# Moving the maximum shift and the centre term from VectorE to TensorE, and a quarter of x from GpSimd to VectorE

### Which function is being tuned?

```python
gf = concat([broadcast(center), neigh - center], -1)      # per order, then 4 orders mixed
x16 = x.astype(float16).astype(float32)
qh = x16.reshape(B * N, k, nheads, headdim)
scores = einsum('bihd,bjhd->bhij', qh, qh) / sqrt(headdim)
attn = softmax(scores, -1)
out = einsum('bhij,bjhd->bihd', attn, qh).reshape(B * N, k, total)
fused = out @ W_lin.T + b_lin
...
h = einsum('oc,bnkc->bonk', W_conv, g)
h = lrelu(instance_norm(h, (2, 3)))
feats = h.max(-1)
```

### What does the change do?

Five things are done together.

- VectorE's subtraction of the maximum is gone; TensorE does it in every step, with a bfloat16 maximum and a bfloat16 negative identity.
- The addition of z is gone. z is made transposed (points on partitions), goes through DRAM, and is read as 21 further rows of the value tile; 21 constant rows (a point indicator) are appended to the transposed weights, so the product contracts over 105 rows and not 84.
- Statistics and second maximum read the product in PSUM.
- GpSimd forms x for three batches, VectorE for the fourth (in all steps but the first of a pass).
- The bias enters z as a matmul with a row of ones.

```diff
+        value_dram = ... (HEADS + 1, SW, BH * OUTS[PASSES[q][1]])
-        mx = sb("mx", [128, 2, BH * HEADS], F32)
+        mx = sb("mx", [128, 2, BH * HEADS], BF16)
-        atT = sb("atT", [COLS, 2, BH * ROWS], F32)
+        atT = sb("atT", [COLS + SPAN, 2, BH * ROWS], F32)
-        val = sb("val", [COLS, SLOTS, BH * 64], F32)
+        val = sb("val", [COLS + SPAN, SLOTS, BH * 64], F32)
...
+            for k in range(2):
+                pool.dma_start(atT[COLS:COLS + SPAN, k, :], d["c_points"])
+            for q in range(len(PASSES)):
+                pool.dma_start(value_dram[q][HEADS, N:N + 16, :], d["c_zero"][:, 0:w])
...
-                src = window(sx[:, 0, :], G * t, [[SW, BH], [1, G], [1, K]])
+                nb = BH if t == 0 else BH - 1
+                src = window(sx[:, 0, :], G * t, [[SW, nb], [1, G], [1, K]])
...
-                    nc.scalar.activation(z[:, par, g, 0:N], bank[7][:, :], ACT.Identity, bias=bias[l][:, 0:1])
+                    nc.scalar.copy(zT[:, g, :], bank[7][:, :])
+                    nc.scalar.dma_start(rows.rearrange("(a p) c -> p a c", p=128), ...)
...
             def shift(p, t, k):
-                if not on_tensor(p, t):
-                    return
                 pe.wait_ge(S["mx_done"], s + 1)
                 nc.tensor.matmul(bank[k][:, 0:BH * COLS], neg_ident[0:ROWS, :], spread(mx[0:ROWS, k, :], SPAN), ...)
...
+            def form_x(p, t, k):            # VectorE
+                freed(dve, STEPS * p + t, "sc_ready")
+                b = BH - 1
+                v.tensor_tensor(xq[:, k, ROWS * b:ROWS * BH]..., window(Sx[p % 2][:, b, :], ...),
+                                window(Frep[p % 2][:, b, :], ...), ALU.subtract)
...
-            def lower(p, t, k):
-                v.tensor_tensor(score_columns(k), score_columns(k), spread(heads(mx[0:ROWS, k, :]), SPAN), ALU.subtract)
-            def output_add(p, t, k):
-                v.tensor_tensor(by_point(ys[:, k, 0:w], l), by_point(bank[Y_BANK[k]][:, 0:w], l), window(z...), ALU.add)
...
             def step(p, t, k):              # VectorE
+                form_x(p, t + 1, 1 - k)
                 behind(score_max, p, t, k)
                 if not late:
                     behind(exp_sum, p, t - 2, k)
-                behind(output_add, p, t - 5, 1 - k)
                 if not late:
                     behind(exp_factor, p, t - 2, k)
-                behind(lower, p, t, k)
                 behind(output_stats, p, t - 5, 1 - k)
                 behind(output_max, p, t - 5, 1 - k)
```

More of the change, by code:

```diff
@@ L88, in constants @@
         "c_edge": all_rows(edge3),
+        "c_points": np.tile(np.pad(ind, ((0, SPAN - G), (0, 0))), (1, BH)).astype(np.float32),
+        "c_zero": np.zeros((16, BH * max(OUTS)), np.float32),
         "c_headmask": ((q[:, None] % C) // 8 == np.arange(HEADS)).astype(np.float32),
@@ L117, in build @@
         perm_dram = nc.dram_tensor("perm_scratch", (NT * BH, 128, M * N), F16, kind="Internal").ap()
-        value_dram = [nc.dram_tensor(f"value_scratch{q}", (HEADS, SW, BH * OUTS[PASSES[q][1]]), F32, kind="Internal").ap()
+        value_dram = [nc.dram_tensor(f"value_scratch{q}", (HEADS + 1, SW, BH * OUTS[PASSES[q][1]]), F32, kind="Internal").ap()
                       for q in range(len(PASSES))]
@@ L136, in build @@
         wdif = [sb(f"wdif{l}", [128, BH * OUTS[l]], F32) for l in range(2)]
-        bias = [sb(f"bias{l}", [128, 1], F32) for l in range(2)]
+        bias = [sb(f"bias{l}", [1, 128], F32) for l in range(2)]
+        ones = sb("ones", [1, 128], F32)
         eps_col = sb("eps_col", [128, 1], F32)
@@ L145, in build @@
         ymax = sb("ymax", [128, 4, NPAD], F32)
-        z = sb("z", [128, 2, 2, NPAD], F32)
+        zT = sb("zT", [128, 2, 512], F32)
         cen16 = sb("cen16", [128, N], F16)
@@ L161, in build @@
         xq = sb("xq", [128, 2, (BH - 1) * ROWS + 128], F16)
-        neg_ident = sb("neg_ident", [128, 128], F32)
-        mx = sb("mx", [128, 2, BH * HEADS], F32)
+        neg_ident = sb("neg_ident", [128, 128], BF16)
+        mx = sb("mx", [128, 2, BH * HEADS], BF16)
         ex = sb("ex", [128, 2, BH * COLS], F32)
@@ L167, in build @@
         at = sb("at", [128, 2, BH * COLS], F32)
-        atT = sb("atT", [COLS, 2, BH * ROWS], F32)
+        atT = sb("atT", [COLS + SPAN, 2, BH * ROWS], F32)
         wlin = [at[0:64, l, 0:256] for l in range(2)]
         wconvT = [atT[0:64, l, 0:128] for l in range(2)]
-        val = sb("val", [COLS, SLOTS, BH * 64], F32)
-        ys = sb("ys", [128, 2, 2 * ROWS], F32)
+        val = sb("val", [COLS + SPAN, SLOTS, BH * 64], F32)
+        chunk_words = sb("chunk_words", [128, 192], F32)
         SET = 2 * BH * HEADS * SW + 2 * BH * SW + 2 * BH * NPAD
@@ L219, in build @@
         scales = sb("scales", [128, 6], F32)
-        chunks = ys[:, 0, 0:128].bitcast(BF16).rearrange("p (c j) -> p c j", c=4)
-        chunks_h = ys[:, 0, 128:192].bitcast(BF16).rearrange("p (c j) -> p c j", c=4)
+        chunks = chunk_words[:, 0:128].bitcast(BF16).rearrange("p (c j) -> p c j", c=4)
+        chunks_h = chunk_words[:, 128:192].bitcast(BF16).rearrange("p (c j) -> p c j", c=4)
         split_rows = ex[0:2 * B * NT, :, :].rearrange("p a b -> p (a b)")[:, 0:256].rearrange("p (a n) -> p a n", a=2)
@@ L266, in build @@
             "cen_done z_psum z_ready unit_psum unit_sb unit_dve unit_out0 unit_out1 first_out0 first_out1 first_out2 first_out3 first_out4 value_in0 value_in1 value_in2 value_in3 "
-            "x_main edge_done x_ready sc_ready mx_done shifted lowered e_ready sum_done r_ready a_ready aT_psum aT_sb "
-            "y_psum ys_done ymax_done "
+            "x_main edge_done x_ready x_last sc_ready mx_done shifted e_ready sum_done r_ready a_ready aT_psum aT_sb "
+            "y_psum ymax_done z_pad z_out0 z_out1 "
             "var_ready std_ready "
@@ L321, in past, with windows_read @@
                 eng.wait_ge(S[name], each * STEPS * (q - 1))
+        def windows_read(eng, q):
+            past(eng, q, "x_ready")
+            if q >= 2:
+                eng.wait_ge(S["x_last"], (STEPS - 1) * (q - 1))
         H0 = CMP - 2 * B
@@ L329, in build, with z_rounds @@
         AFTER = 16
+        def z_rounds(q, g):
+            return sum(l >= g for _, l in PASSES[:q])
         def features(u, l):
@@ L376, in window @@
             return bass.AP(v.tensor, v.offset, [v.ap[0]] + step_list)
-        def on_tensor(p, t):
-            return t in (4, 6) and p > 0 or p == 3 and t in (7, 8, 9, 13, 15, 17, 19, 21, 23, 31, 35, 37) or p < 3 and t in (9, 15, 19, 23, 27)
-        SHIFTS = list(itertools.accumulate((on_tensor(p, t) for p in range(len(PASSES)) for t in range(STEPS)), initial=0))
         def by_head(v):
@@ L500, in replica_in @@
                     features_ready(sp, u, l)
-                    sp.wait_ge(S["zeroed"], 2 + q % 2)
-                    past(sp, q, "x_ready")
+                    sp.wait_ge(S["zeroed"], 1 + q % 2)
+                    windows_read(sp, q)
                 m, b = i // BH, i % BH
@@ L530, in window_in @@
                 s, w = STEPS * p + t, BH * OUTS[PASSES[p][1]]
+                if t == 0:
+                    if p == 0:
+                        sp.wait_ge(S["z_pad"], 16 * len(PASSES))
+                    for g in range(PASSES[p][1] + 1):
+                        sp.wait_ge(S[f"z_out{g}"], 16 * z_rounds(p + 1, g))
                 if p == 0:
@@ L606, in _ @@
             g.memset(xq[:, :, BH * ROWS:], 0.0)
-            g.memset(z[:, :, :, N:NPAD], 0.0).then_inc(S["zeroed"], 1)
+            for k in range(2):
+                pool.dma_start(atT[COLS:COLS + SPAN, k, :], d["c_points"]).then_inc(S["masks"], 16)
+            for q in range(len(PASSES)):
+                w = BH * OUTS[PASSES[q][1]]
+                pool.dma_start(value_dram[q][HEADS, N:N + 16, :], d["c_zero"][:, 0:w]).then_inc(S["z_pad"], 16)
             pool.wait_ge(S["consts"], 16 * 3)
@@ L649, in form_x @@
                     pool.wait_ge(S["sorted_sb"], 3 * BH * (p + 1))
-                src = window(sx[:, 0, :], G * t, [[SW, BH], [1, G], [1, K]])
-                cen = window(fr[:, 0, :], G * t, [[NPAD, BH], [1, G], [0, K]])
-                out = xq[:, k, 0:BH * ROWS].rearrange("p (b n i) -> p b n i", b=BH, n=G)
+                nb = BH if t == 0 else BH - 1
+                src = window(sx[:, 0, :], G * t, [[SW, nb], [1, G], [1, K]])
+                cen = window(fr[:, 0, :], G * t, [[NPAD, nb], [1, G], [0, K]])
+                out = xq[:, k, 0:nb * ROWS].rearrange("p (b n i) -> p b n i", b=nb, n=G)
                 ins = g.tensor_tensor(out, src, cen, ALU.subtract)
@@ L729, in sorted_out @@
                     if b == 0:
-                        act.wait_ge(S["zeroed"], 2 + par)
-                        past(act, q, "x_ready")
+                        act.wait_ge(S["zeroed"], 1 + par)
+                        windows_read(act, q)
                     n = 3 * (BH * q + b)
@@ L765, in z_out @@
```

(62 more changed lines are left out.)

### What does the profiler show before the change?

One profiled execution on the slowest core, in us unless ns is written; L12 is line 12 of the kernel. 1 busy time (PEld: TensorE's weight loads), 2 busy tenths in 40 slices (PEclk: granted clock), 3 DMA queues, 4 the chain that ended last, 5 costly groups with the idle time before them and its releaser, 6 DMA issues.

```text
span 652.6 us, 15775 instructions
## 1 busy us (share of the span) xinstructions
PE 505.8 (78%) x5154; PEld 317.2 (49%) x5154; DVE 561.5 (86%) x1860; ACT 347.9 (53%) x741; POOL 383.1 (59%) x453
## 2 busy tenths in 40 slices
PE   1867874668769777887887799999786878787967
PEld 1622330344435544443565555567454455555746
DVE  6886799869998879999987999999799689999761
ACT  7459895834655535443555464555344463654142
POOL 9230793255558768455875766776575878665000
PEclk9989996867998969899998889999898889999788
DMA  3101622213643540120054556616415311111000
GB/s 80 26 1 40 162 70 57 59 53 105 242 180 114 108 63 23 39 58 15 18 127 110 158 180 186 190 50 150 96 47 181 108 42 32 38 33 29 5 0 33
DMA packets 45353, 53.95 MB, mean 83 GB/s; under 512 B 8032, under 2 KB 34984, under 8 KB 45248
## 3 DMA queue, kind: packets, MB, share of 16 engines
q1 hardware_dynamic: 36108, 46.68, 25.8%
q10 hardware_dynamic: 8320, 6.19, 3.1%
q0 software_dynamic: 848, 0.11, 0.2%
HBM read 29.74 MB, written 15.56 MB: 69 GB/s over the span
## 4 chain that ended last, share of the span: by engine, by line
POOL 39%; issue 22%; DVE 14%; PE 10%; DMA 8%; SPq 3%; ACT 2%; POOLq 0%; ACTq 0%; DVEq 0%
POOL xq L653 20%; POOL at L671 16%; DMA value_scratch<-cen 6%; DVE arena L1388 4%; DVE arena L1409 2%; PE bank L992 2%; PE bank L1159 2%; SPq L411 2%; PE bank L1171 2%; PE bank L1137 1%; ACT cen L758 1%; POOL arena L688 1%; PE bank L999 1%; DMA arena<-split_scratch 1%; PE bank L1129 1%
## 5 line engine op out<-in xcount | busy, mean ns | idle before, releaser
L671 POOL TENSOR_TENSOR at<-ex,rs 120x336 f32<-120x336 f32 x172 | 130.7, 760 | 152.9 <-DVE rs L1537 152.9
L653 POOL TENSOR_TENSOR xq<-arena 128x480 f16<-128x480 f32 x172 | 182.5, 1062 | 25.7 <-ACT arena L741 20.3
L868 ACT ACTIVATE ex<-bank 120x336 f32<-120x336 f32 x172 | 77.6, 451 | 168.6 <-POOL at L671 124.1
L1159 PE MATMUL bank<-ident,at 120*84 120x120 f32 x688 | 111.2, 288 | 49.0 <-POOL at L671 47.4
L1518 DVE TENSOR_REDUCE mx<-bank 120x16 f32<-120x336 f32 x172 | 84.5, 491 | 44.5 <-PE bank L1137 44.2
L876 ACT COPY atT<-bank 84x480 f32<-84x480 f32 x172 | 95.3, 554 | 47.3 <-PE bank L1159 46.6
L1159 PEld LDWEIGHTS bank<-ident,at 120*84 120x84 f32 x688 | 70.5, 129 | 84.8 <-POOL at L671 73.7
L1171 PE MATMUL bank<-atT,val 84*32 84x120 f32 (+1 forms) x1376 | 96.7, 295 | 9.8 <-ACT atT L876 4.6
L1137 PE MATMUL bank<-arena,xq 128*128 128x84 f16 x1376 | 91.9, 215 | 14.4 <-POOL xq L653 5.5
L1137 PEld LDWEIGHTS bank<-arena,xq 128*128 128x128 f16 x1376 | 79.1, 105 | 32.1 <-POOL xq L653 14.7
L1530 DVE TENSOR_REDUCE sm<-ex 120x16 f32<-120x336 f32 x172 | 84.6, 492 | 0.0
(11 more groups left out here) (201 smaller groups left out, 690.7 us busy)
## 6 DMA issues: line engine op xcount, KB each, us to landing
perm_scratch<-arena SPq DMA_DIRECT2D x16, 512.0 KB, 3.4
arena<-perm_scratch SPq DMA_DIRECT2D x16, 512.0 KB, 6.0
val<-value_scratch SPq DMA_DIRECT2D x86, 84.0 KB
arena<-split_scratch SPq DMA_DIRECT2D x8, 512.0 KB, 5.1
val<-value_scratch SPq DMA_DIRECT2D x86, 42.0 KB
arena<-arena SPq DMA_DIRECT2D x48, 66.0 KB
value_scratch<-fT ACTq DMA_DIRECT2D x11, 256.0 KB, 4.9
value_scratch<-cen ACTq DMA_DIRECT2D x11, 256.0 KB, 5.2
```

Source lines behind the costliest of these rows:

```text
L653: ins = g.tensor_tensor(out, src, cen, ALU.subtract)
L671: g.tensor_tensor(by_head(at[0:ROWS, k, :]), by_head(ex[0:ROWS, k, :]), spread(heads(rs[0:ROWS, k, :]), SPAN), ALU.mult).then_inc(S["a_rea ...
L868: nc.scalar.activation(ex[0:ROWS, k, :], bank[k][0:ROWS, 0:BH * COLS], ACT.Exp, scale=HEAD_SCALE)\
L1159: ins = nc.tensor.transpose(bank[2 + k][0:COLS, ROWS * b:ROWS * b + ROWS], at[0:ROWS, k, COLS * b:COLS * b + COLS], ident[0:ROWS, 0:ROWS])
```

### How long did it take before?

| what | value |
|---|---|
| time, median of 3 | 656.72 us |
| profiled execution, its time and its span | 654.41 us, 652.6 us |
| VectorE busy | 561.5 us, 86% |
| TensorE busy (weight loads) | 505.8 us, 78% (317.2 us) |
| GpSimd busy | 383.1 us, 59% |
| ScalarE busy | 347.9 us, 53% |
| maximum of scores, 120x336 from PSUM (L1518), mean | 491 ns |
| sum of exponentials, 120x336 from SBUF (L1530), mean | 492 ns |
| statistics, 128x120 from SBUF (L1558), mean | 267 ns |
| second maximum of 128x120 or 128x240 from SBUF (L1563), mean | 322 ns |
| float32 shift by TensorE (L1147), one of its two matmuls, 330 to 450 us | 533 ns |
| granted TensorE clock, whole span, share of full speed | 0.916 |

### Did it help?

New time over old: 0.993, so faster.

The changed kernel takes 649.64 us (median of 20 runs, 646.09 to 657.35) against 655.28 us before (20 runs): ratio 0.993, 95% interval 0.9906 to 0.9953. It is faster by 5.6 us, under 1%, where 38 us were forecast. The profiled execution has a span of 648.3 us against 652.6.

What follows compares the result with a forecast made beforehand. VectorE's work per step was taken as the bound: 126 us removed, 59 us added, about 67 us net, 60% counted as about 40 us, less 2 us for start and DRAM; 657 minus 38 gives 619 us, between 600 and 642.

Steps and rivals of the forecast that it cites:

- So I take its work per step as the bound: In the 172 steps filling most of the span, VectorE, busy 109.4 of 120 us with few waits, sets the time.
- 60% of the 67 us: Share of VectorE's net relief counted as time saved, about 40 us, since steps with preparation become bound by TensorE.
- The relief itself: VectorE's net relief: 126 us of subtractions and additions removed, 59 us of x formations added, about 67 us net.
- The x on VectorE, set at 350 ns: 168 formations of one batch's x on VectorE, 350 ns each allowing for meeting GpSimd, 59 us in all.
- The centre's way through DRAM: Passing the centre term through DRAM; with the longer start it was to cost 2 us.
- the longer start: Extra time at the kernel's start; with the centre's way through DRAM it was to cost 2 us.
- That TensorE becomes the bound in steps with preparation: With VectorE relieved, steps that also carry preparation become bound by TensorE, so only 60% of the 67 us counts.
- the rival that TensorE is the real bound: TensorE, 89% busy, pays 139 shifts at 0.32 us, 44 us; time stays near 655 us; within 2% was given 0.13.
- GpSimd's x was to lose a quarter: GpSimd, forming x for fewer batches, loses a quarter of its 182.5 us on x.
- Two terms that were put at nothing: Statistics and second maximum reading PSUM cost the same as before; the extra contraction rows on TensorE add no columns.

### Why was the prediction wrong?

The largest cause that a run shows: the fourth batch's x on VectorE waits for GpSimd in 120 of its 168 executions, and that wait lies on the path. With GpSimd forming all of x and the rest of the change kept, the kernel took 638.1 us instead of 649.6; with that move alone on the kernel before, it took 701.2 us instead of 655.8. The second cause is the matmul with one row that adds the bias to the centre term: without it the changed kernel took 640.7 us. With both taken out it took 631.2 us, so 18.4 us of the missing 32 lie in these two.

- "So I take its work per step as the bound", with 60% of the 67 us by which VectorE would be relieved: this step failed. VectorE was busy for 109 of 120 us in the stretch read, but the next bound stood close behind it. A step was a loop through GpSimd and VectorE: reciprocal, multiply, x, and VectorE's operations behind them. In the quiet steps of layer 1 (those without preparation of the next pass) GpSimd's multiply and x alone took 1.74 of 1.94 us, so with these as they were, relief of VectorE could give at most 0.2 us there. With the subtraction and the addition gone and all of x on GpSimd, VectorE was busy for 72.7 us less than before (488.8 against 561.5), and the kernel became 17.6 us shorter, a quarter of it (24.3 us without the bias matmul): the quiet steps of layer 1 took 2.0 us, and those of layer 2 fell from 2.4 to 1.9. In the steps with one-hot rows (VectorE prepares the sorting of the next pass) the two operations had run while GpSimd was busy; with them gone, four one-hot operations took 1.69 us instead of 1.13 and the step stayed at 2.9 us.
- The relief itself was 18.8 us of busy time in the changed kernel, not 67. The operations removed were counted at the sum of their recorded durations, 126 us; their removal took off 72.7, and VectorE's x put 53.9 back on.
- The x on VectorE, set at 350 ns, took 484 ns, 81 us instead of 59 by its records. Its size was the smaller error, and the path was the larger. In steps where GpSimd is idle it takes 0.21 us; beside the multiply it lasts until 0.15 us after the multiply's end. Since maximum, sum and reciprocal follow it and the next multiply needs the reciprocal, the quiet steps became a loop of 2.09 us in both layers: better than 2.4 in layer 2, worse than 1.9 in layer 1. A reduction with one SBUF operand in its place took 256 ns, ran beside the multiply, and the kernel took 638.6 us. The row that showed this was read (GpSimd's x at 1.49 us instead of 1.03 beside a VectorE operation), but as a longer operation, not as an order that closes a loop.
- The Trainium skill, "SBUF — State Buffer", section "Who interferes with whom", says that a VectorE instruction with two SBUF inputs contends with a GpSimd instruction that reads SBUF, that the port pair they share is an exclusive lock, and that tensor_reduce never contends on this chip. The traces agree for GpSimd's multiply and x: 0.74 us for the subtraction beside the multiply, 0.27 us for the reduction in the same place. They differ for GpSimd's TENSOR_SCALAR, which reads SBUF too: the subtraction took 0.27 us in the middle of one of 1.93 us.
- "The centre's way through DRAM" and the longer start were given 2 us together. What cost time in the centre term was the bias, to which nothing was given: a matmul with one row and 512 float32 columns, 1.12 us or more five times. In the profiled execution four of the five were followed by centre matmuls at about half speed, one with a granted clock of 0.50 and 2.08 us instead of 1.13. Steps of 3.4 and 2.9 us became 5.9 and 5.1. No run tests the way through DRAM apart.
- That TensorE becomes the bound in steps with preparation, and the rival that TensorE is the real bound, were not borne out by its extra shifts: with the shift left out of the kernel that takes 631.2 us, it took 635.0 us at a lower granted clock, and typical steps were as long as with it. What did cost on TensorE was a matmul of the preparation that stands between two steps.
- GpSimd's x was to lose a quarter, 45.6 us, and lost 31.9: for three batches it takes 0.82 us instead of 1.03 when nothing holds it up, and up to 1.28 behind VectorE. Two terms that were put at nothing held: the contraction over 105 rows took no longer than that over 84 (290 against 295 ns), nor did statistics and second maximum from PSUM (246 and 325 ns against 267 and 322).

What stays open: the last 14 us between 631.2 us (which leaves out the bias) and the 617 us that 38 us would have given. The one-hot steps, at 2.9 us in both, and the quiet steps of layer 1, at 1.9 and 2.0, account for some of it by the timeline; no run took the waiting out of them. Whether the one-row matmul brings the clock down is not settled either: with GpSimd forming all of x, one of five was followed by slow centre matmuls; and without any such matmul one of five centre parts was slow in the kernel before, one in the changed kernel without the bias, two in the kernel without the shift, and none in the kernel that takes 631.2 us.

### What carries over to other kernels?

Before you move an operation from GpSimd to VectorE, look at what GpSimd runs at that moment: here a VectorE operation with two SBUF operands waited for GpSimd's two-operand operations (0.74 us and not 0.21), and where GpSimd's next operation needs what comes behind, the two engines become one. Before you count an engine's relief as time, work out how long the next engine takes for the same step: here GpSimd needed 1.74 of the 1.94 us. Compare an engine's long operations with the same form elsewhere in the trace; busy time that is waiting cannot be saved, and work taken away in front of it can make the wait longer (1.13 to 1.69 us). A small matmul put between two steps of a full pipeline cost at least all its time: with one row it took 1.12 us, as the centre matmul with 128 rows and 512 columns did in the kernel before (1.13), and five of them cost 7 to 9 us.

### What did the runs show that was not expected?

- Taking 126 us of operations (by the sum of their durations) off VectorE and putting 81 us on lowered its busy time by only 18.8 us, from 561.5 to 542.7. Successive VectorE operations overlap in the records by 0.07 to 0.09 us each (the maximum that begins at 205.48 is shown for 0.49 us, and the sum begins at 205.90), so a removed operation of 0.27 us gives back 0.18 us. With 143 operations fewer that is an estimated 11 of the 26 us that are missing; where the rest went was not traced.
- In the changed kernel the same subtraction of 128x120 elements on VectorE took 0.21 us with GpSimd idle, mostly 0.42 us in layer 2 and 0.74 us in the quiet steps of layer 1, and 0.89 us behind a whole x of GpSimd, ending 0.12 to 0.16 us after GpSimd's operation in all 120 cases in which it waited. Beside GpSimd's TENSOR_SCALAR it took 0.27 us and did not wait.
- Leaving 172 matmuls of 336 columns out of TensorE's order shortened nothing, and the granted clock was lower without them (0.903 to 0.913 against 0.927 to 0.946).
